# Value stage: residual addition moved from VectorE to an accumulating DMA, one tap less on TensorE

## The diff under test

Three taps of j=0 are on TensorE in place of four, so VectorE has 22 tap operations per chunk. ScalarE copies each mixed unit from PSUM into `res`; after two units GpSimd issues a DMA that adds x from DRAM to that half of `res`. The squares and copies of ScalarE wait for this DMA; those of the second half come one iteration later. The stores are issued for each j with a semaphore of its own. In the order of ScalarE, the four tap evictions now follow the last square and copy and the two starts of `acc`.

```diff
-V_PE_TAPS = (ALL_TAPS[:4], (), ())
+V_PE_TAPS = (ALL_TAPS[:3], (), ())
...
-                def load_residual(c, h):
-                    sp.dma_start(res[h][:, :, :], src[:, :, c * NPX + h * HPX:c * NPX + (h + 1) * HPX]).then_inc(s_res[h], 16)
-
...
+                def store(c, j):
+                    sp.wait_ge(s_cp, 12 * c + 6 + 2 * (j + 1))
+                    sp.dma_start(row_block(x1_d, c)[:, j], by_columns(xb)[:, j]).then_inc(s_store[j], 16)
+
+                for c in range(NCH + 2):
                     for h in range(2):
+                        if c > 1:
+                            for j in ((0, 1), (2,))[h]:
+                                store(c - 2, j)
                         if c + 2 < NCH:
...
+                def add_residual(c, h):
+                    pool.wait_ge(s_mev, 4 * c + 2 * (h + 1))
+                    pool.dma_start(res[h][:, :, :], xc.rearrange("j p n -> p j n")[:, :, c * NPX + h * HPX:c * NPX + (h + 1) * HPX],
+                                   accum_op=ALU.add).then_inc(s_res[h], 16)
+                for c in range(NCH):
+                    if c == NCH - 1:
+                        pool.wait_ge(s_yev, 3 * (1 + 4 * NCH))
+                        for j in range(3):
+                            nc.gpsimd.memset(y[1][j][:, R + 1, :], 0.0).then_inc(s_edge, 1)
+                    for h in range(2):
+                        add_residual(c, h)
...
-                        pe.wait_ge(s_x1, 4 * c + q)
+                        pe.wait_ge(s_mev, 4 * c + q)
...
-                        if h == 0 and c > 0:
-                            act.wait_ge(s_store, 48 * c)
+                        act.wait_ge(s_res[h], 16 * (c + 1))
...
+                    if h == 0 and c > 0:
+                        act.wait_ge(s_store[j], 16 * c)
...
+                def evict_mix(c, q):
+                    act.wait_ge(s_mix, 4 * c + q + 1)
+                    if q % 2 == 0 and c > 0:
+                        act.wait_ge(s_cp, 12 * (c - 1) + 6 * (q // 2 + 1))
+                    nc.scalar.activation(res[q // 2][:, :, (q % 2) * PSUM_BANK:(q % 2 + 1) * PSUM_BANK], mix_ps[:, :, :],
+                                         ACT.Copy).then_inc(s_mev, 1)
+
+                for c in range(NCH + 2):
                     s = c % 2
-                    nxt, prev = c + 1 < NCH, c > 0
+                    nxt, prev, late = c + 1 < NCH, 0 < c <= NCH, c > 1
                     if nxt:
                         if prev:
                             act.wait_ge(s_dw, NDW * c)
                         act.wait_ge(s_yev, 3 * (1 + 4 * (c + 1)))
                         for j in range(3):
                             nc.scalar.activation(y[1 - s][j][:, 0:2, 1:W + 1], y[s][j][:, R:R + 2, 1:W + 1], ACT.Copy).then_inc(s_edge, 1)
-                        for q in range(3):
+                    for q in range(UNITS):
+                        if nxt:
                             evict_y(c + 1, q)
-                    if prev:
-                        for j in range(3):
-                            square_and_copy(c - 1, 0, j)
+                        if prev:
+                            evict_mix(c - 1, q)
+                        if late and q < 2:
+                            for j in ((0, 1), (2,))[q]:
+                                square_and_copy(c - 2, 1, j)
+                        if prev and q >= 2:
+                            for j in ((0, 1), (2,))[q - 2]:
+                                square_and_copy(c - 1, 0, j)
                     if nxt:
-                        evict_y(c + 1, 3)
                         for j in (1, 2):
                             start_acc(c + 1, j)
-                        evict_taps(c + 1, 0)
-                    for j in range(3):
-                        if nxt:
-                            evict_taps(c + 1, j + 1)
-                        if prev:
-                            square_and_copy(c - 1, 1, j)
+                        for q in range(UNITS):
+                            evict_taps(c + 1, q)
...
-                def add_residual(c, q):
-                    dve.wait_ge(s_mix, 4 * c + q + 1)
-                    if q % 2 == 0:
-                        dve.wait_ge(s_res[q // 2], 16 * (c + 1))
-                    x = res[q // 2][:, :, (q % 2) * PSUM_BANK:(q % 2 + 1) * PSUM_BANK]
-                    nc.vector.tensor_tensor(x, mix_ps[:, :, :], x, ALU.add).then_inc(s_x1, 1)
...
-                        if c > 0 and n in ADD_AFTER:
-                            add_residual(c - 1, ADD_AFTER[n])
-                for q in range(UNITS):
-                    add_residual(NCH - 1, q)
```

More of the change, by code:

```diff
@@ L688, in v_phase @@
     HPX = NPX // 2
-    ADD_AFTER = {3: 0, 6: 1, 10: 2, 14: 3}
     XO = H * W
@@ L693, in v_phase @@
     s_res = [sem(f"v_residual{s}") for s in range(2)]
-    s_store = sem("v_store")
+    s_store = [sem(f"v_store{j}") for j in range(3)]
     s_y, s_yev = sem("v_y_ready"), sem("v_y_evicted")
@@ L697, in v_phase @@
     s_acc, s_dw, s_diag = sem("v_acc_started"), sem("v_dw_ops"), sem("v_diag")
-    s_mix, s_x1, s_cp = sem("v_mixed"), sem("v_x1"), sem("v_copied")
+    s_mix, s_mev, s_cp = sem("v_mixed"), sem("v_mix_evicted"), sem("v_copied")
     s_sums, s_grp, s_co, s_var, s_std = sem("v_sums"), sem("v_group_means"), sem("v_coefficients"), sem("v_var"), sem("v_std")
@@ L729, in _ @@
                 for h in range(2):
-                    load_residual(0, h)
-                for h in range(2):
                     sp.wait_ge(s_y, 2 * (1 + 2 * (h + 1)))
                     load_half(1, h)
-                for c in range(NCH + 1):
+                def store(c, j):
+                    sp.wait_ge(s_cp, 12 * c + 6 + 2 * (j + 1))
+                    sp.dma_start(row_block(x1_d, c)[:, j], by_columns(xb)[:, j]).then_inc(s_store[j], 16)
+                for c in range(NCH + 2):
                     for h in range(2):
+                        if c > 1:
+                            for j in ((0, 1), (2,))[h]:
+                                store(c - 2, j)
                         if c + 2 < NCH:
@@ L738, in _ @@
                             load_half(c + 2, h)
-                        if c > 0:
-                            sp.wait_ge(s_cp, 12 * (c - 1) + 6 * (h + 1))
-                            if h == 1:
-                                for j in range(3):
[L743 to L746, removed]
+                for j in range(3):
+                    sp.wait_ge(s_store[j], 16 * NCH)
             @block.gpsimd
@@ L751, in _ @@
                     nc.gpsimd.memset(y[0][j][:, 0, :], 0.0).then_inc(s_edge, 1)
-                pool.wait_ge(s_yev, 3 * (1 + 4 * NCH))
-                for j in range(3):
-                    nc.gpsimd.memset(y[1][j][:, R + 1, :], 0.0).then_inc(s_edge, 1)
+                def add_residual(c, h):
[5 more added lines that the diff above has]
+                        pool.wait_ge(s_yev, 3 * (1 + 4 * NCH))
+                        for j in range(3):
+                            nc.gpsimd.memset(y[1][j][:, R + 1, :], 0.0).then_inc(s_edge, 1)
+                    for h in range(2):
+                        add_residual(c, h)
+                for h in range(2):
+                    pool.wait_ge(s_res[h], 16 * NCH)
             @block.tensor
@@ L850, in square_and_copy @@
                     if j == 0:
-                        act.wait_ge(s_x1, 4 * c + 2 * (h + 1))
-                        if h == 0 and c > 0:
-                            act.wait_ge(s_store, 48 * c)
+                        act.wait_ge(s_res[h], 16 * (c + 1))
                     done = 12 * c + 6 * h + 2 * j
```

## The computation

```python
qkv = conv1x1(gn(x), w_qkv) + b_qkv
q, k, v = split(depthwise3x3(qkv, w_dw) + b_dw, 3)
out = attn @ v                      # per head, over channels
x = x + conv1x1(out, w_out) + b_out # the residual addition
...                                 # then the second layer (scans)
```

## Baseline

| | before |
|---|---|
| time, median of 3 (lowest to highest) | 7094.68 us (7093.87 to 7098.57) |
| the profiled execution, its span | 7096.59 us, 7094.8 us |
| PE, DVE, ACT busy over the whole span | 87%, 81%, 57% |
| PE, DVE, ACT busy, 4100 to 4500 us (value stage) | 400.00, 400.00, 248.05 of 400 us |
| DMA engines' mean busy share in that stretch | 0.52 |
| VectorE tap operation L927, start of first to start of last | 2347 ns mean, 3659.3 to 5384.1 us |
| VectorE residual addition L913 | 128 times, 1752 ns median |

### Profiler output for the unedited kernel

One profiled execution on the slowest core, in us unless ns is written; L12 is line 12 of the kernel. 1 busy time (PEld: TensorE's weight loads), 2 busy tenths in 40 slices (PEclk: granted clock), 3 DMA queues, 4 the chain that ended last, 5 costly groups with the idle time before them and its releaser, 6 DMA issues. The chain is left out here.

```text
span 7094.8 us, 69046 instructions
## 1 busy us (share of the span) xinstructions
PE 6168.1 (87%) x27814; PEld 3177.5 (45%) x27814; DVE 5761.3 (81%) x4623; ACT 4025.2 (57%) x4279; POOL 348.2 (5%) x671
## 2 busy tenths in 40 slices
PE   0388888889679888898869999999995999979998
PEld 0245555555445555555534444444442444434444
DVE  8577878777758787777769999999995888867776
ACT  0166666666546666666636665666665777722221
POOL 0000000000000000000000000000000111100000
PEclk9999999999899999999989999999997999989999
DMA  9556555565355655656524555545545999979997
GB/s 414 216 117 148 120 141 138 123 146 120 84 129 121 141 128 132 142 121 146 114 95 160 178 170 185 171 168 180 176 160 151 242 259 260 253 282 391 384 382 320
DMA packets 765807, 1331.54 MB, mean 188 GB/s; under 512 B 21328, under 2 KB 612144, under 8 KB 693808
## 3 DMA queue, kind: packets, MB, share of 16 engines
q1 hardware_dynamic: 728624, 1058.69, 43.9%
q0 software_dynamic: 36864, 268.45, 18.6%
HBM read 707.49 MB, written 301.99 MB: 142 GB/s over the span
## 5 line engine op out<-in xcount | busy, mean ns | idle before, releaser
L550 DVE SCALAR_TENSOR_TENSOR acc<-y,v,acc 128x2048 f32<-128x2048 f32 x1088 | 2495.4, 2347 | 764.3 <-DMA acc<-prod 629.7
L927 DVE SCALAR_TENSOR_TENSOR acc<-y,v,acc 128x2048 f32<-128x2048 f32 x672 | 1530.8, 2347 | 32.1 <-ACT acc L839 32.1
L455 ACT ACTIVATE y<-y_ps,bias_y 128x1024 f32<-128x1024 f32 x384 | 428.6, 1116 | 844.4 <-PE y_ps L385 725.8
L414 PE MATMUL tap_ps<-y,diag 128*128 128x512 f32 x2048 | 891.6, 593 | 0.0
L393 PE MATMUL t_ps<-ident,acc 128*128 128x128 f32 x3072 | 534.0, 287 | 390.2 <-ACT qk_t L462 258.2
L379 PE MATMUL y_ps<-x_hi,wq_hi 128*128 128x512 f32 x1536 | 784.5, 636 | 46.5 <-ACT y L455 45.1
L414 PEld LDWEIGHTS tap_ps<-y,diag 128*128 128x128 f32 x2048 | 382.3, 189 | 462.4 <-issue 462.4
L393 PEld LDWEIGHTS t_ps<-ident,acc 128*128 128x128 f32 x3072 | 331.6, 142 | 556.3 <-ACT qk_t L462 314.6
L462 ACT ACTIVATE qk_t<-t_ps 128x384 f32<-128x384 f32 x1024 | 458.2, 488 | 136.7 <-PE t_ps L393 75.4
L1254 ACT ACTIVATE w_x<-w_x,u_add,u_mul 128x2048 f32<-128x2048 f32 x96 | 192.4, 2084 | 591.9 <-DMA w_x<-x_d 591.9
L1062 ACT ACTIVATE h_u<-h_x,u_add,u_mul 128x1024 f32<-128x1024 f32 x192 | 417.7, 2241 | 183.8 <-DVE h_h L1156 162.3
(11 more groups left out here) (193 smaller groups left out, 7749.3 us busy)
## 6 DMA issues: line engine op xcount, KB each, us to landing
acc<-prod POOLq DMA_DIRECT2D x256, 1024.0 KB, 8.8
x_half<-xc SPq DMA_DIRECT2D x64, 1536.0 KB, 10.3
res<-xc SPq DMA_DIRECT2D x64, 1536.0 KB, 10.2
x_d<-xb SPq DMA_DIRECT2D x96, 1024.0 KB, 8.5
h_x<-x_d SPq DMA_DIRECT2D x96, 1024.0 KB, 9.1
part_d<-h_x SPq DMA_DIRECT2D x96, 1024.0 KB, 8.5
w_x<-x_d SPq DMA_DIRECT2D x48, 2048.0 KB, 17.0
w_p<-part_d SPq DMA_DIRECT2D x48, 2048.0 KB, 13.0
```

The costliest lines, as they stand in the source:

```text
L414: ins = nc.tensor.matmul(tap_ps[q % 2][:, :], diag[:, n, :], shifted(c, 0, tap, q * UR, UR), start=(n == 0), stop=(n == len(QK_PE_TAPS) - 1))
L455: nc.scalar.activation(at, y_ps[:, :, :].rearrange("p h (r w) -> p h r w", w=W), ACT.Identity, bias=bias_y[:, j, b:b + 1]).then_inc(s_yev, 1)
L550: nc.vector.scalar_tensor_tensor(a, shifted(c, j, tap, 0, R), weight(j, tap), a, ALU.mult, ALU.add).then_inc(s_dw, 1)
L927: nc.vector.scalar_tensor_tensor(a, y[s][j][:, dy:dy + R, dx:dx + W], v128[:, 3 if j < 2 else 4, tap:tap + 1], a, ALU.mult, ALU.add).then_ ...
```

## On the chip

The edit cost 3.4% of the run time.

The change makes the kernel slower: 7341.81 us median of 4 runs (7331.68 to 7344.05) against 7095.22 us, a ratio of 1.0344 with a 95% interval of 1.0326 to 1.0362, or +246.6 us. The forecast was 7240 us (7140 to 7330): the right direction, but too small, and the measured median lies above its upper end.

The account below looks back on a forecast made before the run. The prediction took a loop through ScalarE's order to bound the value stage: some 30 chunks at +4.1 us give +123 us, the end DMA about 13 us, making 7231 us; it said 7240 us, range 7140 to 7330.

Parts of the forecast that it names:

- this loop: Value stage: tap eviction 0 stands behind everything else in ScalarE's iteration, making about 58.2 us per chunk against 54.1.
- the last two tap units: TensorE, end of the loop: two tap units wait for tap eviction 0, then take 5.2 us.
- The DMA of 1.5 MB: Accumulating DMA after mix unit 1's eviction: about 13 us by bytes, from 8.8 us for one of 1 MB.
- the mix eviction: ScalarE's eviction of a mix unit: estimated at 1.7 us from 1.27 us for two pieces a third its size.
- The other terms: Rest of the loop: squares-and-copies 3.2 us each, eviction of conv unit 3 1.9, starts of acc 4.1, tap eviction 0.7.
- the stage's end: End of the value stage: the DMA there adds about 13 us.
- The other side: Value stage: overlooked slack absorbs ScalarE's waits, TensorE gapless at 50.7 us per chunk, about 6995 us; faster given chance 0.1.
- the floor: Loop with a DMA of 10 us or less: the same tail behind mix unit 3 still gives 55.4 us per chunk.
- the relief: Value stage: four additions off VectorE for one added tap; TensorE's taps shorten from 13.7 to 10.3 us.

## Looking back

### Why the prediction was too low

**Main cause, foreseen.** ScalarE works in program order, and the change puts its tap evictions behind squares and copies that wait for the accumulating DMA; TensorE's last two tap units wait for the first tap eviction, and so TensorE and VectorE, full before, stand idle in every chunk. With ScalarE's order alone altered and all work kept, the kernel took 7082.84 us instead of 7341.81, 259 us less. The prediction named this loop, from the first half's mixing through the DMA and ScalarE's queue to the last two tap units, and walked along it in the right order. The Trainium skill's "PSUM — Partial Sum Buffer" (Engine vs sequencer instructions) says that the queues of ScalarE, VectorE and GpSimd are strictly first in, first out. Both losses of this case, on ScalarE and on GpSimd, agree with it.

**The loop was mis-sized.** It was put at 58.2 us per chunk, +4.1 us over 30 chunks, or +123 us. Measured from the first-half DMA of chunk 1 to that of chunk 29, 3784.69 to 5491.23 us, it is 60.95 us: +6.85 us over 28 chunks, or +192 us. Two terms were too small. The DMA of 1.5 MB was scaled by bytes from one of 1 MB, to 13 us; between the end of the mix eviction and the first square lie 15.5 us (4573.71 to 4589.23). This DMA runs beside a load and stores and landed 15.2 us after its issue; that of the second half, with less company, took 10.7 us. That the company makes the difference is inferred from these two cases, as no run took it away. The median of all 64 of these DMAs is 11.4 us, below the 13 put: it is the one in the loop that was too short. And the last two tap units were put at 5.2 us, at the pace that they had without gaps; behind a wait they took 7.0 us or more in 22 of 26 chunks, at a mean granted clock of 0.76 in the pair that starts at 4606.04 us. Matmuls of no use in TensorE's waits left 13 of 27 slow and took 24.8 us off the time. The other terms came out a little shorter than put: the mix eviction takes 1.45 us, not 1.7.

**One step was missing.** The prediction counted for the stage's end only the DMA's latency, about 13 us. It overlooked that GpSimd, too, works in program order: the clearing of the bottom row of `y` for the last chunk, which VectorE's taps need, now stands behind the residual DMAs of chunk 30, and VectorE stood 54.78 us for it. With the clearing alone put one chunk earlier, the kernel took 7294.15 us, 47.7 us less. That lies within the predicted range, but only by its width: the loop would still have been 69 us too small.

**The end of the stage.** From VectorE's last tap to the square root on ScalarE it is 64.0 us after (5615.40 to 5679.43) and was 45.0 us: +19 us, where 13 had been put for the DMA's latency alone. The three losses, 192, 47 and 19 us, sum to 258 us against +248 us between the two square roots. About 7 of the 10 us too many lie in the last step, from chunk 30 to chunk 31: from first-half DMA to first-half DMA it takes 90.5 us after the change and 43.5 us with the clearing put earlier, which makes the 47; in the kernel before it took 50.8 us (second residual additions of the two chunks on VectorE, 5349.69 to 5400.46), so against that kernel the loss is 39.7 us. The rest is open.

**The other side and the floor.** The way to a faster kernel was seen as TensorE gapless at 50.7 us per chunk, with ScalarE's waits lost in slack. That did not come. The floor with a fast DMA had been put at 55.4 us per chunk (its terms give 55.3); in a kernel that leaves out the DMA of each chunk's first half the mean was 55.03 us, most chunks took 54.63, and that kernel took 7153.04 us, still 0.85% slower than before. So ScalarE's order alone already costs what the saved tap gives, and the DMA's latency comes on top.

**What the relief was worth.** VectorE lost its additions as foreseen, but a relief of both full engines buys only what the third lets through: with ScalarE's order mended, a chunk took 52.67 us against 54.1 before, and even then the kernel was only 0.15% faster. At 1.4 us less per chunk, 28 chunks give some 40 us, and 12 us were measured; in its trace VectorE still waits 38.8 us for GpSimd's clearing in the last chunk. That this wait takes the rest is read from the trace and not shown: the kernel with both mended was not run.

### What to carry to other kernels

Where an engine's work goes in program order, a new wait delays all that stands behind it: for each wait that a change adds, list what follows it on that engine and ask who needs that. Put evictions that feed the bottleneck ahead of work that waits for a DMA and that nobody needs soon, and look at the last iteration of every engine on its own. Price a DMA by where it runs, beside which loads, and TensorE's work behind a wait by its clock there.

### What the runs showed of the hardware

An accumulating DMA of 1.5 MB from DRAM, issued by GpSimd, landed after 10.7 us with less traffic beside it and after 15.2 us beside a load and stores. The Trainium skill's "DMA: Bandwidth & Descriptors" (Anatomy of one DMA — SWDGE (gpsimd) path) has a fit of 2.0 us plus bytes over 436 GB/s, by which an estimate would be 5.6 us. The measurement, of a DMA that also adds, decides here.

In one chunk of the changed kernel the granted clock was 1.00 in eight units without a gap, and 0.76 on average in each of the two pairs of tap units, one behind a wait of 3.7 us and one behind 2.8 us; over the stage, 22 of 26 second pairs were slow, with records of 7 us and more in place of 5.4. With matmuls of no use in those waits, about 2 us were left ahead of the second pair, and 13 of 27 were slow. With the first half's DMA left out there is one wait per chunk, of 3.7 us, and 7 of 29 were slow. So the waits bring the clock down, but not by the length of the last one alone; what decides between a fast and a slow pair stays open. The Trainium skill's "TensorE: Matmul & The Clock Gate" (Part 1) says that the clock has two levels, 1.2 and 2.4 GHz, and that activity releases the higher one. By it, 1.00 is 2.4 GHz throughout and 0.76 a mean over both levels; the runs agree on the activity, in that the matmuls of no use made the kernel 24.8 us faster.
